# Register loads of the second attention pass: offsets used without a copy, and three products of zeros beside each load

## The diff under test

The three fixed sets of registers go; each round allocates 16 registers of its own, the load writes into them, and `snap` is told to take them as they are (`donate=True`) and not to copy them. And each select begins with three products of a 128x128 matrix of zeros with 512 columns of zeros, added to bank 0, where they change nothing: that is 3 x 67 products and as many weight loads.

```diff
-            tile_regs = [[pe.alloc_register(f"pe_bin{h}_{k}") for k in range(GB)] for h in range(3)]
+            tile_regs = lambda j: [pe.alloc_register(f"pe_bin{j}_{k}") for k in range(GB)]
...
             def b_select(j):
-                pe.load(tile_regs[j % 3], g2.bin_row[0:1, j * GB:(j + 1) * GB])
-                offs[j % 3] = [pe.snap(r, min_val=0, max_val=NBIN * BIN) for r in tile_regs[j % 3]]
+                for _ in range(3):
+                    mm(PS[0][:, :], zero16[:, 0:P], zero16[:, :], start=False, stop=False, skip_group_check=True)
+                regs = tile_regs(j)
+                pe.load(regs, g2.bin_row[0:1, j * GB:(j + 1) * GB])
+                offs[j % 3] = [pe.snap(r, donate=True, min_val=0, max_val=NBIN * BIN) for r in regs]
                 pe.wait_ge(b_ot, j + 1)
```

## What the kernel has to compute

```python
e = leaky_relu(a_src[src] + a_dst[dst], negative_slope=0.2)
e_max = segment_max(e, dst, num_segments=M)
ee = exp(e - e_max[dst])
denom = segment_sum(ee, dst, num_segments=M)
msg = h[src] * (ee / (denom[dst] + 1e-16))[:, :, None]
agg = segment_sum(msg, dst, num_segments=M)
```

## Where the time went without the edit

| what | value |
|---|---|
| median of three runs | 5252.97 us |
| the profiled execution's own time | 5240.06 us |
| its span, first to last instruction | 5238.3 us |
| TensorE products busy | 4162.6 us, 79% of the span |
| VectorE busy | 3565.2 us, 68% |
| GpSimd busy | 3508.6 us, 67% |
| ScalarE busy | 1620.1 us, 31% |
| second attention pass, first select to last sum | 4674.6 us to 5067.5 us |

### Its profile

One profiled execution on the slowest core, in us unless ns is written; L12 is line 12 of the kernel. 1 busy time (PEld: TensorE's weight loads), 2 busy tenths in 40 slices (PEclk: granted clock), 3 DMA queues, 4 the chain that ended last, 5 costly groups with the idle time before them and its releaser, 6 DMA issues.

```text
span 5238.3 us, 87605 instructions
## 1 busy us (share of the span) xinstructions
PE 4162.6 (79%) x23918; PEld 2647.3 (51%) x23918; DVE 3565.2 (68%) x8820; ACT 1620.1 (31%) x4219; POOL 3508.6 (67%) x3320
## 2 busy tenths in 40 slices
PE   7789947888888878888888875888998988887750
PEld 3567834444444445444444445555565555556640
DVE  7788845666666666777677758666666666666666
ACT  0778932333333323333333321112112111122220
POOL 3888866777777764777777771777777776644420
PEclk9999978999999999999999985999999999985555
DMA  1200015333333343333333344222222238852228
GB/s 29 51 2 2 2 21 155 96 93 96 93 95 95 95 86 102 97 98 98 98 98 98 98 93 120 54 49 52 49 48 52 49 51 45 45 71 89 93 67 273
DMA packets 252560, 405.69 MB, mean 77 GB/s; under 512 B 76512, under 2 KB 167070, under 8 KB 252312
## 3 DMA queue, kind: packets, MB, share of 16 engines
q0 software_dynamic: 127488, 229.95, 23.6%
q1 hardware_dynamic: 88476, 140.24, 8.3%
q10 hardware_dynamic: 36348, 32.38, 1.8%
HBM read 342.66 MB, written 59.22 MB: 77 GB/s over the span
## 4 chain that ended last, share of the span: by engine, by line
POOL 51%; issue 19%; PE 8%; DMA 3%; DVE 3%; SPq 0%; DVEq 0%; ACT 0%; POOLq 0%; ACTq 0%
POOL phase L540 32%; POOL big L576 19%; PE ps L883 3%; PE ps L891 3%; DMA phase<-gcn_table,gcn_tables 1%; DMA phase<-expert_out 1%; PE ps L715 1%; PE ps L739 1%; PE ps L672 1%; DVE phase L1730 1%; DMA big<-gat_table,gat_tables 1%; DVE big L1311 1%; DVE big L1321 0%; PE ps L706 0%; DMA gcn_table<-big 0%
## 5 line engine op out<-in xcount | busy, mean ns | idle before, releaser
L540 POOL DMA_INDIRECT phase<-gcn_table,gcn_tables x1664 | 1758.9, 1057 | 619.6 <-issue 498.3
L739 PE MATMUL ps<-phase 128*128 128x256 f32 x3328 | 1069.2, 418 | 256.8 <-DMA phase<-gcn_table,gcn_tables 246.5
L576 POOL DMA_INDIRECT big<-gat_table,gat_tables x1072 | 1011.6, 944 | 368.9 <-issue 359.8
L672 PE MATMUL ps<-node_tiles 128*128 128x512 f16 (+1 forms) x6144 | 1104.6, 314 | 162.9 <-ACT node_tiles L917 110.5
L917 ACT ACTIVATE node_tiles<-node_tiles,late 128x128 f16<-128x128 f16 x2048 | 709.9, 393 | 1551.9 <-DVE node_tiles L1247 1549.1
L1381 DVE TENSOR_TENSOR big<-big,ps 128x256 f32 x1664 | 696.1, 418 | 519.4 <-PE ps L739 430.9
L672 PEld LDWEIGHTS ps<-node_tiles 128*128 128x128 f16 x6144 | 510.1, 97 | 726.4 <-ACT node_tiles L917 240.5
L1567 DVE TENSOR_REDUCE red<-ps 128x4 f32<-128x512 f32 x1072 | 725.6, 687 | 213.0 <-PE ps L821 211.9
L739 PEld LDWEIGHTS ps<-phase 128*128 128x128 f32 x3328 | 526.8, 192 | 555.5 <-issue 296.6
L1246 DVE TENSOR_SCALAR node_tiles<-iota,late 128x1072 f16<-128x1072 f16 x1024 | 565.0, 552 | 210.9 <-PE ps L672 157.8
L531 POOL DMA_INDIRECT gcn_scattered<-big x416 | 542.4, 1304 | 209.2 <-issue 209.2
(11 more groups left out here) (276 smaller groups left out, 4067.0 us busy)
## 6 DMA issues: line engine op xcount, KB each, us to landing
phase<-gcn_table,gcn_tables POOLq DMA_INDIRECT x1664
expert_out<-phase ACTq DMA_DIRECT2D x196, 128.0 KB, 1.8
phase<-expert_out SPq DMA_DIRECT2D x49, 512.0 KB, 5.2
phase<-ffn_in_t SPq DMA_DIRECT2D x48, 512.0 KB
phase<-gat_dlo_rows SPq DMA_DIRECT2D x34, 512.0 KB, 3.6
big<-gat_table,gat_tables POOLq DMA_INDIRECT x1072
big<-gat_dlo_rows SPq DMA_DIRECT2D x33, 512.0 KB, 3.3
gcn_table<-big SPq DMA_DIRECT2D x14, 896.0 KB, 4.4
```

What stands on the lines that cost most here:

```text
L540: pool.indirect_dma_start(out=msg[t % RING], out_offset=None, in_=table[:, :], in_offset=bass.IndirectOffsetOnAxis(ap=g.idx[:, t:t + 1], a ...
L576: pool.indirect_dma_start(out=gat_rows[:, t, :], out_offset=None, in_=TR[:, :], in_offset=bass.IndirectOffsetOnAxis(ap=g2.idx[:, t:t + 1], ...
L672: last = mm(to, g.oh_lo[0:g.EP, k, j, :], g.oh_hi[0:g.EP, k, at:at + w], start=False, stop=False, skip_group_check=True)
L739: last = mm(PS[6 + k // 2 % 2][:, half:half + D], SC[:, h % 2, k, :], msg[slot], start=True, stop=True, skip_group_check=True)
```

## Expected

TensorE's sequencer was taken to bound every round of the second attention pass. Copies -27.7, zeros +2.0 and round 0 +0.8 gave -24.9 us: 5215 us for the profiled execution, 5228 for the median, range 5220 to 5244.

## On the chip

New time over old: 0.9947, so faster.

The changed kernel takes 5227.73 us, the median of four runs (5222.03 to 5229.59), against 5254.56 us for four runs of the kernel before (5251.65 to 5257.34). The ratio is 0.9947 with a 95% interval of 0.9930 to 0.9964, so 27.8 us less, between 18.9 and 36.8. The forecast was 5228 us, 24.9 us less.

A forecast was written before the change was run, and what follows sets the result against it.

The forecast's parts named there:

- The bound: Second attention pass: TensorE's sequencer, not the array, sets the time of a round, 5.86 us.
- (1) The copies: Each round but round 0: two packed register copies and their hand-overs go, 0.42 us a round, 27.7 us in all.
- late next: Second pass at 5.45 us a round: DVE's wait falls to about 1.6 us, but neither DVE nor the sum's margin takes over.
- (2) The zeros: Before each load: three products of zeros hidden from the array cost the sequencer 0.03 us a round, 2.0 us in all.
- The DRAIN: Program's end: an instruction that started before the seven closing products ahead of it, taken as evidence for cheap zeros.
- the 1.292 us: Round 0's register load, 0.185 us over the median 1.107: either the price of issuing beside zeros or of a first load.
- (3) Round 0: Opening of the pass: three more zeros behind the seven opening ones start the first select 0.8 us later.
- The clock: Second pass: TensorE's clock rises in more than half of the cases, bringing no more than 1 us at the closing products.
- no price for zeros or addresses: Rival, each round: zeros or address operations take the gain back, giving 5243 to 5253 us; chance 0.09.
- no copies under another line: Rival, each round: register copies come back under another line and only the zeros' cost is left, 5256 us; chance 0.06.
- nothing from the clock: Rival, second pass: the clock rises to 2.4 GHz, products' time halves and DVE binds, 119 us less, 5134; chance 0.05.
- a load that starts with its zeros: Against the rival that each load waits for the array's zeros, 58 us more, 5311, or 5268 at the higher clock; chance 0.04.

## Review

### Why the prediction was right, point by point

**The bound.** "The sequencer is the bound in all parts of the round" held. The argument was the pitch of the products against their columns; the risen clock, which left the pitch at 0.132 us for the select and 0.121 for the sum, and the fixed offsets, which took the pitch away at the low clock, show it from both sides.

**(1) The copies.** Predicted 0.42 us a round and 27.7 us in all; measured without zeros 5.864 - 5.445 = 0.419 us a round and 399.19 - 371.76 = 27.4 us in the pass. What was said to be late next, DVE, still waits 1.4 to 1.5 us in the rows above (1.6 forecast), and the floor behind TensorE, 3.96 us from DVE's rows, was 3.90 when TensorE was out of the way.

**(2) The zeros.** Predicted 0.03 us a round, 2.0 us; measured 0.006 a round and 0.7 us in the pass between the changed kernel and the one without zeros, 0.001 and 0.5 between the kernel before and the one with them. The two profiles of the changed kernel are themselves 0.4 us apart in the pass, so no price stands out clearly. The DRAIN and the first load were the right rows to price it by; the 1.292 us, which the prediction left open between two readings, was that of a first load, as DVE's row had hinted. The rule of the Trainium skill that was weighed there ("TensorE: Matmul & The Clock Gate", Step-by-step: what each phase is for: 62 ns a product with the decoder off) would make three products 0.19 us, an estimate; these runs show 0.008 us at most. Which setting of the decoder they had, no run here shows.

**(3) Round 0.** Predicted 0.8 us, measured none. The mechanism was half seen. The first select did start later, 4.24 us behind the first opening product and not 3.45, but it was done as early:

```profile
4689.96 1.49 PE L878 MATMUL ps<-zero 128*128 128x512 f16 x3
4691.24 1.32 PE L886 MATMUL ps<-late,phase 128*128 x16
```

Its 16 products took 1.32 us, not 2.13, since the sequencer had begun to issue them while the zeros still ran: the first address operation of line 886 starts at 4690.3, 3.3 us behind the first opening product, and that of the kernel before 3.4 us behind it (4674.5 less 4671.15). DVE's first read of bank 7 starts 5.59 us behind the first opening product, and 5.61 in the kernel before. So here too the sequencer set the end of the select, and the prediction had put the array on the path. It allowed for this ("make some of it good") in the steady rounds and forgot it in the first.

**The clock.** I expected it to rise in more than half of the cases and to give back 1 us at the closing products. It did rise to 1.00 in both profiles of the changed kernel, but only for a few microseconds around the first two selects, behind the ten zeros there, and it fell back to 0.50 for all steady rounds. In the first of the two profiles:

```profile
4692.30:4695.70 3.40, 2.75 (x19) 1.59 (x19) 2.70 (x7) 0.69 (x2) 0.00 (x0) 1.00 0.58 229
4695.70:5059.40 363.70, 357.46 (x2316) 252.43 (x2316) 254.38 (x460) 105.23 (x268) 168.15 (x134) 0.50 0.27 92
```

From the last select to DVE's read of the closed banks took 13.27 and 12.76 us, against 12.74 before, so nothing came back there; in the two kernels whose clock rose in the steady rounds it took 12.32 and 12.35. That the clock would be worth nothing to a round was right.

**The sum.** Predicted -24.9 us from -27.7 + 2.0 + 0.8; the pass gave -26.8 and -27.2 in two profiles, from -27.4 + 0.7 + 0. The two small terms were too dear, by 2 us together. That the median came within 0.3 us of the forecast is luck on top of a sound sum: the interval reaches 9 us to either side, the pass gained 2 us more than forecast, and the median of the kernel before had risen by 1.6 us. The step from one profiled execution to the median did not carry over either: by the sum the profiled execution of the changed kernel would take 5215 us, and it took 5229.25, as its pass began 15.9 us later. The rivals fell one by one: no price for zeros or addresses, no copies under another line, nothing from the clock, and a load that starts with its zeros.

### What to carry to other kernels

Where a product's place is a register's value, look at the sequencer before the array: if the pitch of the products doesn't grow with their columns, the address operations, register copies and register loads in front of them may be the bound. In this kernel each tenth of a microsecond taken from them was won once per round, and that would end where VectorE takes over, at 3.90 us a round. Filling such an idle time with products that need no address cost nothing and won nothing here; it only moved the chain's share to another name. And measure a stage by its own length in the trace, when executions differ by more than the change outside of it.

### What the runs showed of the hardware

A plain product issued beside others is nearly free for the sequencer: three with their weight loads 0.001 to 0.008 us. A product whose operand or target is addressed by a register costs 0.117 to 0.132 us, at 1.2 and at 2.4 GHz alike.

A register load costs by the register: 1.105 us for 16, 0.590 for 8, so by an estimate from these two sizes 0.064 each on top of 0.075. The first load of the pass costs 0.19 us more.

A weight load that the trace shows as 0.104 us long does not hold its successor for so long. In the kernel with fixed offsets the select's 16 weight loads of 128 columns and products of 24 are (0.58 - 0.18) / 15 = 0.027 us apart at the low clock (0.18 is the last product's own time there). In the Trainium skill, "TensorE: Matmul & The Clock Gate" has a price near either figure: P / 1.2, which is 0.107 us for 128 columns (LDWEIGHTS), and for its fast weight load, which takes the weights in four chunks of 32 columns, a theory of 32 cycles that it gives for fp8 (Weight-path perf modes), by an estimate 0.027 us at 1.2 GHz. The weights here are bf16. For how close the loads can follow, the trace has the second figure all the same, and the duration shown for one load is nearer to the first.
